# Rows of x loaded into the accumulators slice by slice, and a last iteration of its own, in a graph network layer

## What was changed

The x rows come in 58 slices of 56 columns (the last ones overlap), two DMAs per pair, one into `sums_1` and one with three strided parts into `sums_v`, from a new array `xv` in DRAM that holds the same numbers. Each pair's slices wait until those of the pair before have landed. The loads of edges for an iteration that doesn't exist are gone, and the last iteration of TensorE and ScalarE is written behind their loops, without the work of a following one.

```diff
+    X_SLICE = math.ceil(NN / pairs)
...
-            with sp.register("sync_iteration") as reg:
+            with sp.register("x_column") as x_col, sp.register("sync_iteration") as reg:
+                sp.sem_inc(s_xsum, 32)
                 sp.reg_mov(reg, 0)
                 with sp.Fori(0, pairs) as v:
...
+                    sp.reg_alu(x_col, v * X_SLICE, NN - X_SLICE, ALU.min)
+                    c = bass.ds(sp.snap(x_col, min_val=0, max_val=NN - X_SLICE), X_SLICE)
+                    sp.wait_ge(s_xsum, v * 32 + 32)
+                    sp.dma_start(sums_1[S_CH:P, c], xa_d[0:S_CH, c]).then_inc(s_xsum, 16)
+                    sp.dma_start(sums_v[3 * V_CH:P, :].rearrange("p (s n) -> p s n", n=NN)[:, 0:5:2, c],
+                                 xv_d[:, :, c]).then_inc(s_xsum, 16)
+
                     c = bass.ds((v + 1) * PAIR_ATTR, PAIR_ATTR)
                     sp.wait_ge(s_attr, v * 16 + 16)
                     sp.dma_start(attr[:, c], attr_d[:, c]).then_inc(s_attr, 16)
 
                 it = counted(sp, reg)
-                for half, (a, b) in enumerate(HALVES):
-                    sp.wait_ge(s_hid_mm, it * 2 + (half + 1))
-                    sp.dma_start(edges[:, a:b], edges_d[pairs - 1, :, a:b]).then_inc(s_edges[half], 16)
-
-                sp.dma_start(sums_1[S_CH:P, :], xa_d[0:S_CH, :]).then_inc(s_xsum, 16)
-                for i, v_i in enumerate((xa_d[S_CH:S_CH + V_CH, :], xa_d[S_CH + V_CH:P, :], xb_d)):
-                    sp.dma_start(sums_v[3 * V_CH:P, 2 * i * NN:(2 * i + 1) * NN], v_i).then_inc(s_xsum, 16)
-
                 sp.wait_ge(s_prod, it * NG + NG)
...
-            n_it = act.value_load(passes_i[0:1, pairs:pairs + 1], min_val=pairs, max_val=pairs * max_passes)
-            with act.Fori(0, n_it) as it:
-                silu(it + 1, 0, False)
-                silu(it + 1, 1, False)
+            last_it = act.value_load(passes_i[0:1, pairs + 1:pairs + 2], min_val=pairs - 1,
+                                     max_val=pairs * max_passes - 1)
+            def copy_sums(it):
                 for u in (0, 1):
...
+            with act.Fori(0, last_it) as it:
+                silu(it + 1, 0, False)
+                silu(it + 1, 1, False)
+                copy_sums(it)
+            copy_sums(last_it)
...
-                    pe.wait_ge(s_hid, it * 2 + 2)
+                    pe.wait_ge(s_hid, it * 2)
...
+            def iteration(it, last):
                 mlp_pair(it, 1)
                 turn(it, 0)
                 sum_group(it, 0)
-                hidden_half(it + 1, 0)
+                if not last:
+                    hidden_half(it + 1, 0)
                 mlp_pair(it, 2)
                 turn(it, 1)
                 sum_group(it, 1)
                 sum_group(it, 2)
                 sum_group(it, 3)
                 mlp_pair(it, 3)
-                hidden_half(it + 1, 1)
+                if not last:
+                    hidden_half(it + 1, 1)
                 sum_group(it, 4)
                 sum_group(it, 5)
-                mlp_pair(it + 1, 0)
+                if not last:
+                    mlp_pair(it + 1, 0)
                 sum_group(it, 6)
                 sum_group(it, 7)
+
+            with pe.Fori(0, last_it) as it:
+                iteration(it, False)
+            iteration(last_it, True)
             turn(n_it, 0)
             turn(n_it, 1, last_b=True)
...
-            pe.wait_ge(s_xsum, 4 * 16)
+            pe.wait_ge(s_xsum, (pairs + 1) * 32)
```

More of the change, by code:

```diff
@@ L81, with build @@
 CROSS = [(0, 2, -1, 1), (1, 0, -1, 2), (1, 2, 1, 0), (2, 0, 1, 1), (0, 1, 1, 2), (2, 1, -1, 0)]
-def build(nc, xa_d, xb_d, x_d, src_d, dst_tiles_d, dst_units_d, attr_d, edges_d, node_d, weights_d, out_d, n_nodes):
+def build(nc, xa_d, xb_d, xv_d, x_d, src_d, dst_tiles_d, dst_units_d, attr_d, edges_d, node_d, weights_d, out_d, n_nodes):
     node_tiles = math.ceil((n_nodes + 1) / P)
@@ L121, in build @@
     base_i = sb("base_i", [P, n_units], I32)
-    passes_i = sb("passes_i", [P, pairs + 1], I32)
+    passes_i = sb("passes_i", [P, pairs + 2], I32)
     ARENA = 2 * NN + node_tiles * FEAT
@@ L469, in _ @@
             nc.vector.tensor_copy(passes_i[:, 0:pairs], pair_passes[:, :])
-            link(nc.vector.tensor_copy(passes_i[:, pairs:], total[:, :]))
+            nc.vector.tensor_copy(passes_i[:, pairs:pairs + 1], total[:, :])
+            link(nc.vector.tensor_scalar(passes_i[:, pairs + 1:], total[:, :], -1.0, None, ALU.add))
             dve.sem_inc(s_ctl, 1)
@@ L769, in _ @@
             pe.wait_ge(s_ctl, 1)
+            last_it = pe.value_load(passes_i[0:1, pairs + 1:pairs + 2], min_val=pairs - 1,
+                                    max_val=pairs * max_passes - 1)
             n_it = pe.value_load(passes_i[0:1, pairs:pairs + 1], min_val=pairs, max_val=pairs * max_passes)
-            with pe.Fori(0, n_it) as it:
+            def iteration(it, last):
                 mlp_pair(it, 1)
@@ L856 @@
     xb[:, :n] = vectors[2]
+    xv = np.zeros((V_CH, 3, NN), x.dtype)
+    xv[:, :, :n] = vectors.transpose(1, 0, 2)
     node = np.zeros((NN,), a.dtype)
@@ L884 @@
         place(4 + i, 2 * V_CH, OUT_V[CROSS[5 - 2 * i][3]], l2v[S_CH + V_CH:])
-    arrays = {"xa": xa, "xb": xb, "x": x, "src": src_t, "dst_tiles": dst_t,
+    arrays = {"xa": xa, "xb": xb, "xv": xv, "x": x, "src": src_t, "dst_tiles": dst_t,
               "dst_units": dst_p.reshape(pairs * 2, UNIT), "attr": attr_t, "edges": edges, "node": node, "weights": w}
```

## The computation

```python
h_s, h_v = s @ lin1_ws * a, einsum(v, lin1_wv) * a           # per node
hid = silu(edge_scalars @ fc_w1 / 8)                          # per edge, 64 -> 64
w1, w2, w3, w4, w5 = split(hid @ fc_w2 / 8)                   # per edge, 64 -> 224
es, ev = h_s[edge_src], h_v[edge_src]                         # gather
mid = products of w1..w5, es, ev and edge_attr (e0, e1)       # incl. a dot and a cross product
agg_s, agg_v = segment_sum(mid, edge_dst) / 4                 # scatter by destination
pre = [s, v] @ sc_w * a + agg @ lin2_w * a                    # x rows enter here a second time
x = layernorm(x + concat(silu(pre_s[:, :64]), sigmoid(pre_s[:, 64:]) * pre_v))
```

## The kernel as it stood

| What | Before |
|---|---|
| median of 3 runs | 1131.69 us (1130.79 to 1131.99) |
| profiled execution, its own time | 1132.75 us |
| its span in the trace | 1131.0 us |
| TensorE busy | 1050.4 us (93%) |
| VectorE busy | 841.7 us (74%) |
| GpSimd busy | 810.6 us (72%) |
| ScalarE busy | 153.0 us (14%) |
| bytes moved by DMA | 107.68 MB in 109310 packets |
| chain that ended last | POOL 33%, issue 33%, DMA 16%, DVE 7%, PE 4% |

### One profiled run, no edit

The page is one execution under the profiler, slowest core; times in us unless marked ns, Lnnn a source line. Parts: engine busy times, 40 slices in busy tenths (PEclk is TensorE's granted clock), DMA queues, the critical chain, the costliest instruction groups (busy, mean ns, idle before and its releaser), DMA issues.

```text
span 1131.0 us, 21896 instructions
## 1 busy us (share of the span) xinstructions
PE 1050.4 (93%) x4432; PEld 572.4 (51%) x4432; DVE 841.7 (74%) x2469; ACT 153.0 (14%) x296; POOL 810.6 (72%) x843
## 2 busy tenths in 40 slices
PE   6799999999999999999999999999999999999694
PEld 6454554545544545445454454544545445454394
DVE  4677777777877778787787777877777777776475
ACT  3201111110111101111111111111110111111022
POOL 6677777777777777777777777777777777777223
PEclk8999999999999999999999999999999999999898
DMA  6433333343433333334343343333433333334602
GB/s 181 110 100 99 84 99 85 97 102 82 101 89 94 99 84 99 96 87 102 82 102 99 84 100 84 99 101 82 102 83 101 99 84 99 85 98 104 162 2 71
DMA packets 109310, 107.68 MB, mean 95 GB/s; under 512 B 57334, under 2 KB 87584, under 8 KB 109140
## 3 DMA queue, kind: packets, MB, share of 16 engines
q0 software_dynamic: 38976, 66.57, 24.6%
q1 hardware_dynamic: 66932, 38.93, 13.1%
q10 hardware_dynamic: 3392, 2.06, 0.6%
HBM read 103.44 MB, written 4.05 MB: 95 GB/s over the span
## 4 chain that ended last, share of the span: by engine, by line
POOL 33%; issue 33%; DMA 16%; DVE 7%; PE 4%; POOLq 3%; DVEq 2%; SPq 0%; ACT 0%
POOL arena L359 33%; DMA arena<-h_table,index 14%; DVE arena L536 3%; PE bank L809 3%; DMA index<-src_dram 1%; DVE selector L566 1%; POOLq L227 1%; DVE sums_v L581 1%; DMA dst_units<-dst_units_dram 1%; DVE arena L527 1%; POOL arena L247 1%; DVEq L581 1%; DVEq L608 1%; POOLq L354 1%; PE bank L744 1%
## 5 line engine op out<-in xcount | busy, mean ns | idle before, releaser
L359 POOL DMA_INDIRECT arena<-h_table,index x812 | 773.4, 953 | 259.9 <-issue 232.8
L744 PE MATMUL bank<-arena,selector 128*128 128x416 f32 x1624 | 636.7, 526 | 47.7 <-DVE arena L536 47.5
L744 PEld LDWEIGHTS bank<-arena,selector 128*128 128x128 f32 x1624 | 290.8, 191 | 301.3 <-issue 165.7
L536 DVE TENSOR_TENSOR arena<-bank,arena 128x288 f32<-128x288 f32 x812 | 334.8, 448 | 0.0
L527 DVE TENSOR_TENSOR arena<-bank,arena 128x256 f32<-128x256 f32 x464 | 181.2, 390 | 164.7 <-DMA arena<-h_table,index 157.2
L728 PE MATMUL bank<-weights,hidden 64*128 64x224 f32 x1632 | 217.2, 379 | 2.5 <-DVE arena L536 2.5
L728 PEld LDWEIGHTS bank<-weights,hidden 64*128 64x128 f32 x1632 | 136.5, 186 | 150.5 <-issue 112.4
L391 ACT ACTIVATE hidden<-bank 128x512 f32<-128x512 f32 x118 | 64.1, 544 | 621.9 <-PE bank L718 621.9
L581 DVE TENSOR_TENSOR sums_v<-bank,sums_v 64x96 f32 x590 | 139.6, 252 | 6.4
L566 DVE TENSOR_TENSOR selector<-arena,attr 128x1024 f32<-128x1024 f32 x116 | 126.2, 1088 | 19.8 <-PE bank L744 18.5
L718 PE MATMUL bank<-edges,weights 128*128 128x512 f32 x236 | 116.3, 574 | 2.0 <-ACT hidden L391 2.0
(11 more groups left out here) (57 smaller groups left out, 188.4 us busy)
## 6 DMA issues: line engine op xcount, KB each, us to landing
edges<-edges_dram SPq DMA_DIRECT2D x59, 256.0 KB
arena<-h_table,index POOLq DMA_INDIRECT x812, 2.6
edges<-edges_dram SPq DMA_DIRECT2D x59, 192.0 KB, 2.7
index<-src_dram SPq DMA_DIRECT2D x174, 2.0 KB, 1.6
attr<-attr_dram SPq DMA_DIRECT2D x59, 28.0 KB
arena<-x_dram SPq DMA_DIRECT2D x1, 1120.0 KB, 5.6
index<-src_dram SPq DMA_DIRECT2D x58, 1.0 KB
h_table<-arena ACTq DMA_DIRECT2D x1, 880.0 KB, 5.0
```

The source lines that it names most:

```text
L359: pool.indirect_dma_start(out=gathered[:, j, :], out_offset=None, in_=table, in_offset=bass.IndirectOffsetOnAxis(ap=index[g // 2][:, col:c ...
L536: last = nc.vector.tensor_tensor(products[:, g, k, 2 * S_CH:].rearrange("p (i a c) -> p i a c", i=3, a=3), kinds, ev, ALU.mult)
L744: last = nc.tensor.matmul(sums_ps[ab][:, 0:PROD], selector[:, j * P:(j + 1) * P], products[:, g, k, :], start=(t == 0), stop=(t == TILES - 1))
```

## A guess before measuring

GpSimd's gathers were taken to set the loop's pace, about 17.5 us an iteration, 58 times, with TensorE close behind. Sum: 1131.7 - 9.7 - 0.7 + 0.9 = 1122.2 us, range 1119 to 1131.

## On the chip

The edit cost 1.0% of the run time.

The kernel became 1% slower: 1145.3 us (1143.69 to 1146.92, median of 4 runs) against 1131.84 us (median of 4, one more than in the table of the kernel before), ratio 1.0105, interval 1.0088 to 1.0123. The profiled execution after took 1143.69 us, its span is 1141.9 us.

A forecast was written before the change was run, and what follows sets the result against it.

The forecast's parts named there:

- The gain at the end: After the loop: last gathers land as in any iteration, returning 9.7 us; left-out MLP products return 0.7 us.
- the missing MLP work: TensorE's tail: leaving out a following iteration's MLP products and hidden-layer matmuls, counted as 0.7 us gained.
- TensorE's stall: In the loop: 1 to 1.5 us more SyncE issue before edges stalls TensorE once per iteration, still at GpSimd's pace.
- The 0.5 us that it was said to have to spare: In the loop: TensorE has about 0.5 us to spare per iteration, busy 17.37 of 18 us.
- The slower outcome: In the loop: the stall passes on 0.5 us in each of 58 iterations, total about 1150 us; slower given 0.14.
- GpSimd is a whole iteration ahead in its buffers: In the loop: GpSimd's lead of a whole iteration, given for expecting TensorE to run later but at GpSimd's pace.
- its pace of 1.25 us per gather: In the loop: one gather of 0.95 us plus 0.30 us of issue, 14 times an iteration, about 17.5 us.
- The term of 0.9 us: Estimated loss of 0.9 us for straight-line code behind the loop and for small loads beside the gathers.

## Looking back

### Why the prediction was wrong

**Main cause.** The change made the kernel 13.5 us slower (1145.3 against 1131.84 us) because GpSimd's gathers became longer, by 20.6 us in the profiled execution (773.4 to 794.0 us for 812), while the end of the kernel became 9.7 us shorter. One gather per iteration starts while VectorE makes the second selector (the selector is the matrix that assigns edges to nodes, made in two operations per iteration, each a product of two SBUF operands), and stands until that is over. With only that VectorE operation moved ahead of the third group's products, and slices and late edges left as they were, the gathers took 768.6 us and the kernel 1118.82 us, ratio 0.9869 to the kernel before.

**How the change brought it about.** SyncE issues two slice loads ahead of the attributes and the next edges, so the edges are issued 6.6 us after an iteration's first gather instead of 4.7. The sixth gather starts at 6.25 us and now shares the transfers with them: by the packet records it lands 2.87 us after its start instead of 2.30 (medians), while the fifth, beside which the edges moved before, went from 3.17 to 2.25. VectorE's products that wait for the sixth begin some 0.5 us behind its landing, at 9.6 us instead of 9.4. The second selector follows on them and starts at 10.88 us instead of 10.48, ends at 11.84, and the tenth gather starts at 11.25. That the delay is enough by itself was shown: three reads of a loop count in SyncE's order, with no slices and no other change, cost 23.7 us. That the delay is needed was shown too: with the same slices issued behind the edges the kernel took 1125.55 us, ratio 0.9928, close to the 0.9916 that was forecast for the change. The middle link, that the edges' transfer is what makes the sixth gather land late, is read from the traces; no run changed the size of that transfer.

**The gain at the end** was forecast as 9.7 us from the last gathers landing on time and 0.7 us from the missing MLP work. The first held: last gather to last copy fell from 15.43 to 5.93 us, the whole end from 78.0 to 68.3. In the kernel before, the gathers of the last iteration landed up to 11.1 us after their start, and TensorE, idle for 3.3 us while it waited, then ran at a granted clock of 0.50 from 1056 to 1058 us; after the change they landed within 3.5 us and the granted clock stayed at 1.00. The second gave nothing visible beside it: 10.4 us were forecast for both and 9.7 measured, and 5.93 us is even longer than the 5.69 us of the iteration before the last. With the large loads kept at the end, and only the last iteration made separate and the superfluous loads of edges dropped, 3.5 of the 15.4 us went away, 2.4 of them before the last gather had landed. The share of TensorE's superfluous work in the rest is open. It did not lie in slack there: in the kernel before, TensorE had no idle time that the profile marks from 1059.90 us to the last copy at 1068.44, and 1.9 us of that were work for the iteration that does not exist: MLP products of 1.03 us at 1065.71, and the hidden layer's matmuls of this line of the timeline:

```profile
1062.07 0.91 PE L718 MATMUL bank<-edges,weights 128*128 128x384 f32 x2
```

**TensorE's stall** was forecast: it would wait for edges once in every iteration and run later, at GpSimd's pace. It did wait, 76.4 us in all. That this did not set the pace is right: with the selector moved it still waited 53.1 us, 0.9 us an iteration, and an iteration took 17.5 us. The 0.5 us that it was said to have to spare were thus read too low from its busy time. The slower outcome that the prediction named, about 1150 us from the stall passing on 0.5 us an iteration, lies near the measured 1145.3 us by luck: the loop did lose 20.6 us where 29 were given, but by another path.

**The step that failed** is "GpSimd is a whole iteration ahead in its buffers", taken to mean that it keeps its pace of 1.25 us per gather, with 0.9 us in all for code and for loads beside the gathers. The buffers are indeed free, but GpSimd is not ahead of its reader: in the changed kernel VectorE took up the sixth gather's rows some 0.5 us after they landed, so its late landing moved VectorE's work at once. And the pace held only because VectorE's second selector ended just about when the tenth gather started, at 11.42 against 11.28 us after an iteration's first gather (medians), where up to 0.13 us of overlap costs nothing: there was nothing to spare, and before the change 23 of 58 tenth gathers were already stretched. The selector moved by 0.4 us, and this cost 0.36 us per iteration. The term of 0.9 us was mis-sized; the gathers' added time measured 20.6.

The Trainium skill, "SBUF — State Buffer", section "SBUF: two separate sides", says that a VectorE instruction with two SBUF inputs and a GpSimd instruction that reads SBUF exclude each other, and that the later one blocks fully rather than slowing down. For the gather the traces agree: it reads its indices in SBUF, and when it is held up it ends 0.81 to 0.82 us after the selector's end, however much of the selector was left (529.91 to 530.72 us in one iteration of the changed kernel). Products with one operand in PSUM stretch no gather: 150 gathers before the change and 127 after it started at least 0.04 us into one with over 0.15 us of it to go, and none took more than 0.97 us. For VectorE the traces do not agree, and they decide: before the change 57 of the 58 second selectors started 0.15 to 0.70 us after a gather's start, while that gather ran, and none took longer than 0.96 us, like those that started with no gather running. So a running gather did not hold up the selector for its whole length. Nor was a gather held up when the two started together: it took 0.95 us with the selector 0.01 us ahead, the selector then took 1.00 us, and with 0.08 us ahead the gather took 1.69 us. A gather that shuts VectorE out only for a short time near its start would fit all this, but no run shows what it does inside.

### What to carry to other kernels

Where GpSimd's gathers set the pace, look at what VectorE does at the moment each gather starts: lay its operations with two SBUF inputs just behind a start, and hang them on nothing that can land late. A delay on an engine with slack can change the alignment of two others; add up the durations of the pacing instruction, not only the waits, to find it. In a loop, put small optional loads behind the large ones that the next stage needs, not ahead of them.

### What the hardware showed that was not expected

- A gather of 0.945 us took up to 1.74 us when VectorE's selector operation (0.96 us, both inputs in SBUF) started over 0.04 us ahead of it or, in one case, 0.034 us. It took 0.95 us when the selector started up to 0.03 us ahead, with it or later; between 0.03 and 0.04 us both were seen. A shift of some 0.05 us decided over 0.75 us.
- The same selector operation, started while a gather was already running, was not slowed: 0.95 to 0.96 us in the kernel before.
- A separate last iteration of TensorE and ScalarE behind the loop cost nothing that can be seen: with it, and without the superfluous loads of edges, the kernel took 0.9964 of the time before.
